# Five columns of one-hot keys in place of six, the middle column multiplied by halves

**Trace summary.** How to read it: one execution, slowest core, us unless ns; L and a number is a source line. 1 busy time by engine, 2 the same in 40 slices (tenths; PEclk the granted TensorE clock), 3 DMA queues, 4 the chain that set the end, 5 groups by cost and what they waited for, 6 DMA issues and landing times.

```text
span 617.8 us, 8546 instructions
## 1 busy us (share of the span) xinstructions
PE 579.7 (94%) x3090; PEld 330.3 (53%) x3090; DVE 335.4 (54%) x623; ACT 322.6 (52%) x577; POOL 285.7 (46%) x398
## 2 busy tenths in 40 slices
PE   4789999989999999999999999999999999999992
PEld 3566565554455455556555555655555654444451
DVE  5859999986478224336523234642323661243476
ACT  3558898886453444445444334633444543444364
POOL 5012222221402476764567664376566555656520
PEclk9978999999999999999999999999999999999996
DMA  6025976996000000000000000000000000000012
GB/s 171 15 61 119 125 130 129 123 131 68 1 1 2 1 0 1 0 1 0 2 2 0 1 0 1 1 0 1 0 2 0 2 1 0 1 0 1 0 49 60
DMA packets 32220, 18.55 MB, mean 30 GB/s; under 512 B 4657, under 2 KB 31256, under 8 KB 32176
## 3 DMA queue, kind: packets, MB, share of 16 engines
q1 hardware_dynamic: 29050, 13.91, 14.2%
q0 software_dynamic: 1856, 3.90, 3.4%
q10 hardware_dynamic: 1270, 0.16, 0.2%
HBM read 2.84 MB, written 1.60 MB: 7 GB/s over the span
## 4 chain that ended last, share of the span: by engine, by line
PE 75%; ACT 9%; DMA 8%; DVE 5%; issue 1%; SPq 1%; ACTq 0%; DVEq 0%
PE PS L800 40%; PE PS L777 9%; PE PS L781 9%; DMA A<-stage 7%; PE PS L612 5%; ACT spread L1019 5%; PE PS L788 4%; PE PS L787 4%; PE PS L717 3%; ACT stage L1007 1%; SPq L501 1%; DMA bmsg<-in_L_gnn_b_msg 1%; PE PS L708 1%; DVE parts L1182 1%; DVE hot_key L1350 1%
## 5 line engine op out<-in xcount | busy, mean ns | idle before, releaser
L571 POOL CAST ring<-A 128x896 f16<-128x896 uint8 (+8 forms) x324 | 249.5, 808 | 201.1 <-PE PS L800 185.4
L800 PE MATMUL PS<-ring,parts 128*128 128x448 f16 (+2 forms) x1372 | 270.7, 353 | 2.6 <-DVE parts L1182 1.9
L800 PEld LDWEIGHTS PS<-ring,parts 128*128 128x128 f16 x1372 | 133.6, 98 | 129.5 <-issue 10.5
L1400 DVE SCALAR_TENSOR_TENSOR pre_n<-PS,small,gate_r 128x448 f32<-128x448 f32 (+2 forms) x35 | 23.9, 684 | 207.2 <-PE PS L788 207.2
L1071 ACT ACTIVATE ring<-A 128x896 f16<-128x896 uint8 (+9 forms) x144 | 106.0, 773 | 0.1
L1054 ACT ACTIVATE gate_r<-PS,small 128x448 f32<-128x448 f32 (+2 forms) x35 | 22.2, 633 | 143.9 <-PE PS L781 143.9
L717 PE MATMUL PS<-spread,parts 128*128 128x448 f16 x294 | 72.3, 355 | 7.5 <-ACT spread L1019 7.3
L1019 ACT ACTIVATE spread<-A 128x1056 f16<-128x1056 uint8 (+1 forms) x75 | 70.4, 948 | 12.9 <-DMA A<-stage 12.9
L562 POOL DMA_DIRECT2D A<-stage x50 | 26.7, 535 | 100.9 <-ACT stage L1007 99.5
L708 PEld LDWEIGHTS PS<-hot_row,hot_key 128*128 128x128 bf16 x588 | 46.6, 127 | 22.3 <-ACT stage L1007 10.0
L777 PE MATMUL PS<-hT,wT 128*128 128x448 f32 (+2 forms) x140 | 58.5, 541 | 0.0
(11 more groups left out here) (152 smaller groups left out, 507.8 us busy)
## 6 DMA issues: line engine op xcount, KB each, us to landing
A<-stage SPq DMA_DIRECT2D x150, 66.0 KB, 3.8
A<-stage POOLq DMA_DIRECT2D x50, 66.0 KB, 3.6
out<-y SPq DMA_DIRECT2D x4, 256.0 KB, 2.4
y<-in_x SPq DMA_DIRECT2D x3, 256.0 KB, 6.3
y<-in_x SPq DMA_DIRECT2D x2, 384.0 KB
out<-y SPq DMA_DIRECT2D x2, 192.0 KB, 2.0
edges_dst<-in_dst SPq DMA_DIRECT2D x1, 195.3 KB
w_raw<-in_L_gnn_W_ih SPq DMA_DIRECT2D x1, 192.0 KB
```

Of the source, the lines that this page charges most:

```text
L571: last = nc.gpsimd.tensor_copy(to, data)
L800: mm = pe.matmul(PS[:, AGG_BANKS[(t * LEGS + b) % 2], 0:cols(t, b)], parts[:, k, part, :], ring[:, SLOT_OF[at_piece] % SLOTS, k % 2, 0:col ...
```

**Starting point.**

| what | before |
|---|---|
| median of 3 runs (lowest, highest) | 617.01 us (616.32, 618.32) |
| span of the profiled execution | 617.8 us |
| PE busy | 579.7 us (94%) |
| DVE busy | 335.4 us (54%) |
| ACT busy | 322.6 us (52%) |
| chain that ended last, by engine | PE 75%, ACT 9%, DMA 8%, DVE 5% |
| chain, line L1350 (one-hot keys) | 1% |
| issues of `stage` to `A` on SyncE | 150 of 66.0 KB, 3.8 us to landing |
| DVE idle before L1350 in all | 4.1 us |

**Computes.**

```python
row, col = src, dst
def step(h, _):
    messages = h[col] @ W_msg.T + b_msg
    agg = segment_sum(messages, row, num_segments=3125)
    gi, gh = agg @ W_ih.T + b_ih, h @ W_hh.T + b_hh
    r, z = sigmoid(i_r + h_r), sigmoid(i_z + h_z)
    n = tanh(i_n + r * h_n)
    return (1 - z) * n + z * h, None
h = scan(step, x, length=5)
out = layernorm(x + h)
```

**Modification.** A one-hot key array had six columns, with the middle column twice, each time with zeros for the other side's rows, and the columns interleaved. Now it has five, each laid out contiguously. The comparison on VectorE makes 1280 elements in place of 1536, with the compared key stored twice (DUP) so that the innermost run is two elements. TensorE multiplies the middle column in two matmuls of 64 rows each; that of side 1 comes after the other work of the pair's turn, just ahead of the next pair, and `counted` is signalled from there. The keys' zero fill on GpSimd falls away.

```diff
@@ -165,13 +165,13 @@
         AT_HOTS = counting.offset
         iota_high = counting.next("iota_high", [P, HIGH, DUP], BF16)[:, :, :]
         iota_low = counting.next("iota_low", [P, LOW], BF16)[:, :]
-        iota_key = counting.next("iota_key", [P, P, KEYS], BF16)[:, :, :]
-        hot_key = counting.next("hot_key", [P, HOTS, 2, P, KEYS], BF16)
+        iota_key = counting.next("iota_key", [P, P], BF16)[:, :]
+        hot_key = counting.next("hot_key", [P, HOTS, 2, COLS, P], BF16)
         hot_row = counting.next("hot_row", [P, HOTS, 2, COLS, CW], BF16)
 
         hot_high = counting.next("hot_high", [P, 2, PT * COLS, HIGH, DUP], BF16)
         hot_low = counting.next("hot_low", [P, 2, PT * COLS, LOW], BF16)
-        keyT = counting.next("keyT", [P, PAIRS, KEYS], BF16)
+        keyT = counting.next("keyT", [P, PAIRS, COLS, DUP], BF16)
         highT = counting.next("highT", [P, PAIRS * COLS, DUP], BF16)
         lowT = counting.next("lowT", [P, PAIRS * COLS, DUP], BF16)
         valT = counting.next("valT", [P, PAIRS * COLS, DUP], BF16)
...
@@ -698,17 +698,31 @@
             fast = pe.value_load(flag, min_val=0, max_val=1)
             with pe.If(fast == 1):
 
+                def add(p, side, c, rows, start=False, stop=False):
+                    slot = p // 2 % HOTS
+                    return pe.matmul(PS[:, COUNT_BANKS[p % 2], side * CW:(side + 1) * CW],
+                                     hot_key[rows, slot, p % 2, c, :], hot_row[rows, slot, p % 2, c, :],
+                                     start=start, stop=stop)
+
+
+
                 def count(p):
                     if p >= 2:
                         pe.wait_ge(*kept(p - 2))
                     pe.wait_ge(hots_ready, p // 2 + 1)
-                    slot = p // 2 % HOTS
-                    for side in sides(p):
-                        for n, c in enumerate(COLS_OF[side]):
-                            mm = pe.matmul(PS[:, COUNT_BANKS[p % 2], side * CW:(side + 1) * CW],
-                                           hot_key[:, slot, p % 2, :, 3 * side + n], hot_row[:, slot, p % 2, c, :],
-                                           start=(n == 0), stop=(n == 2))
-                    mm.then_inc(counted, 1)
+                    add(p, 0, MIDDLE, slice(0, HALF), start=True).then_inc(halves_added, 1)
+                    add(p, 0, 0, slice(0, P))
+                    mm = add(p, 0, 1, slice(0, P), stop=True)
+                    if len(sides(p)) == 1:
+                        mm.then_inc(counted, 1)
+                    else:
+                        add(p, 1, 3, slice(0, P), start=True)
+                        add(p, 1, 4, slice(0, P))
+
+                def count_rest(p):
+                    if len(sides(p)) == 2:
+                        pe.wait_ge(halves_added, p + 1)
+                        add(p, 1, MIDDLE, slice(HALF, P), stop=True).then_inc(counted, 1)
 
                 def both_parts(k, bank, moving):
 
...
@@ -731,6 +745,8 @@
                     return both_parts(k, LATE_BANK, late[:, k % LATE, :])
 
                 for p in range(PAIRS):
+                    if p:
+                        count_rest(p - 1)
                     count(p)
                     if X_SOONER + p < -(-KT // 4):
                         turn_nodes(X_SOONER + p)
...
@@ -987,10 +1003,11 @@
             act.wait_ge(distance_made, 1)
             nc.scalar.activation(apart_key[0:PAIRS, :, :], apart_key[0:PAIRS, :, :], ACT.Sign, scale=-1.0, bias=key_far[0:PAIRS, :],
                                  accum_out=matched).then_inc(matched_made, 1)
-            act.wait_ge(keys_zeroed, 1)
             act.wait_ge(slots_turned, KEY_AT + 1)
-            nc.scalar.activation(keyT[:, :, 0:2], turned(KEY_BANKS[0])[:, :, 0:2], ACT.Copy)
-            nc.scalar.activation(keyT[0:HALF, :, 2], turned(KEY_BANKS[0])[0:HALF, :, 2], ACT.Copy).then_inc(slots_kept, 1)
+            nc.scalar.activation(keyT[:, :, 0:MIDDLE, :], turned(KEY_BANKS[0])[:, :, 0:MIDDLE].unsqueeze(3).to_broadcast([P, PAIRS, 2, DUP]),
+                                 ACT.Copy)
+            nc.scalar.activation(keyT[0:HALF, :, MIDDLE, :], turned(KEY_BANKS[0])[0:HALF, :, MIDDLE].unsqueeze(2).to_broadcast([HALF, PAIRS, DUP]),
+                                 ACT.Copy).then_inc(slots_kept, 1)
             for u in range(LOWS_SOONER, SOONER):
                 high_part(0, u)
             act.wait_ge(flag_set, 1)
...
@@ -1325,11 +1342,11 @@
             dve.wait_ge(b_in, 32)
             nc.vector.tensor_tensor(brz, bih[:, 0:2], bhh[:, 0:2], ALU.add)
 
-            dve.wait_ge(keys_zeroed, 1)
             dve.wait_ge(slots_turned, KEY_AT + 1)
             turned = PS[:, KEY_BANKS[1], 0:COLS * PAIRS].rearrange("p (c n) -> p n c", c=COLS)
-            nc.vector.tensor_copy(keyT[:, :, 4:6], turned[:, :, 3:5])
-            nc.vector.tensor_copy(keyT[HALF:P, :, 3], turned[HALF:P, :, 2]).then_inc(keys_kept, 1)
+            nc.vector.tensor_copy(keyT[:, :, MIDDLE + 1:COLS, :], turned[:, :, MIDDLE + 1:COLS].unsqueeze(3).to_broadcast([P, PAIRS, 2, DUP]))
+            nc.vector.tensor_copy(keyT[HALF:P, :, MIDDLE, :],
+                                  turned[HALF:P, :, MIDDLE].unsqueeze(2).to_broadcast([HALF, PAIRS, DUP])).then_inc(keys_kept, 1)
             dve.wait_ge(lines_made, 1)
             dve.wait_ge(slots_kept, HIGH_AT + 1)
             high_and_low(0)
...
@@ -1347,8 +1364,11 @@
                     k, half = divmod(d, 2)
                     if d >= HOTS:
                         dve.wait_ge(counted, 2 * (d - HOTS) + 2)
-                    nc.vector.tensor_tensor(hot_key[:, d % HOTS, :, :, :], iota_key.unsqueeze(1).to_broadcast([P, 2, P, KEYS]),
-                                            keyT[:, 2 * d:2 * d + 2, :].unsqueeze(2).to_broadcast([P, 2, P, KEYS]), ALU.is_equal)
+                    nc.vector.tensor_tensor(
+                        hot_key[:, d % HOTS, :, :, :].rearrange("p h c (m d) -> p (h c) m d", d=DUP),
+                        iota_key.rearrange("p (m d) -> p m d", d=DUP).unsqueeze(1).to_broadcast([P, 2 * COLS, P // DUP, DUP]),
+                        keyT[:, 2 * d:2 * d + 2, :, :].rearrange("p n c d -> p (n c) d").unsqueeze(2).to_broadcast(
+                            [P, 2 * COLS, P // DUP, DUP]), ALU.is_equal)
                     if half == 0:
                         dve.wait_ge(factors_made, 3 * (k + 1))
                     n = 2 * COLS
```

More of the change, by code:

```diff
@@ L28 @@
 COLS = 5
-KEYS = 6
+MIDDLE = 2
 HIGH, LOW = 6, 22
@@ L308, in gnn_kernel @@
         ends_in, edges_in, w_msg_in, w_in = sem("ends_in"), sem("edges_in"), sem("w_msg_in"), sem("w_in")
-        tail_zeroed, zeroed, consts_made, keys_zeroed, lines_made = (
-            sem(n) for n in ("tail_zeroed", "zeroed", "consts_made", "keys_zeroed", "lines_made"))
+        tail_zeroed, zeroed, consts_made, lines_made = (
+            sem(n) for n in ("tail_zeroed", "zeroed", "consts_made", "lines_made"))
         prep_chain = sem("prep_chain")
@@ L324, in gnn_kernel @@
         hots_ready, counted, count_kept, last_kept = sem("hots_ready"), sem("counted"), sem("count_kept"), sem("last_kept")
+        halves_added = sem("halves_added")
         stored = [sem(f"stored{i}") for i in range(STAGED // PT)]
@@ L541, in _ @@
             nc.gpsimd.memset(key_far, P / 2).then_inc(consts_made, 1)
-            nc.gpsimd.memset(keyT[:, :, :], 0.0).then_inc(keys_zeroed, 1)
             nc.gpsimd.iota(iota_high.rearrange("p a d -> p (a d)"), pattern=[[1, HIGH], [0, DUP]], base=0,
@@ L547, in _ @@
                            allow_small_or_imprecise_dtypes=True)
-            nc.gpsimd.iota(iota_key.rearrange("p m c -> p (m c)"), pattern=[[1, P], [0, KEYS]], base=1,
+            nc.gpsimd.iota(iota_key, pattern=[[1, P]], base=1,
                            channel_multiplier=0, allow_small_or_imprecise_dtypes=True).then_inc(lines_made, 1)
```

**After the run.** The edit cost 2.6% of the run time.

The changed kernel takes 634.62 us (634.14 to 634.75) against 617.66 us of the kernel before on the same chip: a ratio of 1.0258, 95% interval 1.0226 to 1.029. It is 17 us slower, outside the range of the forecast.

The account below looks back on a forecast made before the run. It took VectorE to set the counting stage's pace until about 105 us, then SyncE's stores. Some 2 us saved less 0.6 us for the late signal gave about 1.3 us gained: 615.7 us, between 611.5 and 619.5 us.

Parts of the forecast that it names:

- VectorE's saving: Counting stage: 256 fewer elements save about 0.135 us in each of 50 comparisons, 6.7 us of VectorE.
- some 2 us left: Counting stage: about 1 us at its start plus part of 3.4 us from about 55 to 105 us.
- The limit of 4.34 us a tile: Counting stage, from about 105 us: SyncE's six stores a tile, 0.72 us each, set the pace.
- a delay of 0.5 to 1 us paid once at the start of the stage: Counting stage: counts signalled one turn later start copies and stores later, once and not per tile; 0.6 us in the sum.
- TensorE waits for others here: Counting stage: contiguous weights may load in less than 127 ns, but TensorE waits for others, so no gain was counted.
- The stated other way: Count-to-products loop: 0.2 us longer in some 20 tiles, 4 us lost less 1 us gained, 620 us; slower had chance 0.23.

**Why the prediction was wrong.**

The forecast was a gain of 1.3 us, 615.7 us; the kernel got 17 us slower. Point by point:

- **VectorE's saving was right in size, and it was given back as forecast, but wholly.** Expected: 0.135 us for each of 50 comparisons, most of it given back because the stores are no faster, and some 2 us left. Measured: 952 to 825 ns, 0.127 us. With the five columns alone (no late signal, and all 128 rows of the middle column multiplied on both sides, which counts the other side's edges too) the kernel took 618.21 us against 618.03 us before, a ratio of 0.9998 (0.9969 to 1.0027): at most 1.9 us gained. A tile's keys started every 3.67 us at first in place of 3.94, but over the stage a tile took 4.07 us in place of 4.10, and ScalarE waited 10.5 us for landed tiles between 60 and 140 us, before 9.2. The limit of 4.34 us a tile that the forecast read from SyncE's row was set too high: the stores followed at 4.07 us.
- **The step that failed, and the main cause: the late signal was taken as a delay of 0.5 to 1 us paid once at the start of the stage.** It costs about 11 us, spread over the first eight turns. With all rows on both sides, the late signal made 629.46 us of 618.21 us. In these turns, one to a pair, TensorE also makes the messages of the first step. With the late signal a pair's last matmul stands behind these messages, ScalarE's copy waits for it (2.38 us in a turn), the high part of the messages (their rounding to f16) stands behind the copy, the low part (the rest) behind that, and the next turn's messages need the low part. Work that ran side by side became one chain, and a turn took 3.68 us on average in place of 2.32 us. With the signal still late, but the high part moved ahead of the copy on ScalarE, a turn took 2.32 us again and the kernel 618.98 us in place of 629.46 us: cutting that chain gave 10.5 of the 11.3 us back. TensorE's granted clock, 0.50 while the chain lasted, is a part of this: raising it to 0.98 by matmuls that nobody reads took four turns from 13.27 to 10.94 us, and cutting the chain took them to 7.55 us.
- **The 64-row matmuls were not priced at all;** the prediction said that TensorE waits for others here. In the changed kernel the weight loads stand still for 0.37 us ahead of each pair's halves, a tile takes 4.38 us in place of 3.94, and TensorE sets the pace. Going from all 128 rows to halves, with the signal late in both, the time went from 629.46 to 634.62 us, some 5 us, and a tile from 4.02 to 4.38 us. When the second half gets a stretch of its own, at the end of its own turn, each pair takes 0.24 us more (5.33 us a tile, 648.6 us in all). The Trainium skill, TensorEngine Tiling (Array Packing), Key Properties, says that a change of the tiling mode drains the engine. The trace agrees with that: the 0.37 us stand where the matmuls go from 128 rows to 64, and from 60 to 140 us these loads stand still, with no other engine to wait for, 27.2 us in all with the halves and 1.1 us with all 128 rows.
- **The stated other way had the late signal lose time, but at the wrong place.** It was a longer loop from count through store and cast in each of 20 tiles, 4 us. With all rows and the late signal a tile did take 4.02 us rather than 3.94, but with the high part first, and the signal late in every tile, the time was that of the kernel before (ratio 1.0014, 0.9984 to 1.0044).

Put in one after another, the five columns, the late signal and the halves cost 0.2, 11.3 and 5.2 us. In another order the parts come out otherwise: taking the late signal away from the first eight pairs alone, with the halves kept, gave 628.15 us, 6.5 us less and not 11. A half in its own turn adds a second stretch of 64-row matmuls at the start, and TensorE counted as busy there without a gap from 30 to 50 us, at a granted clock of 0.50. How much of that kernel's remaining delay of 4.1 us at the first cast is the second stretch and how much the low clock was not tried.

**What to carry to other kernels.**

Before moving a signal later in one engine's program, list what stands behind the waiter in the waiter's own order: everything behind it gets the delay too, as the high parts did here, and if any of that feeds the work now ahead of the signal, parallel work turns into a chain paid in every turn. Look for such a place in the starting turns, which hold extra work, and not in the steady ones alone. And price matmuls of fewer rows by the gap that switching leaves, not by their rows: here the halves made a tile 0.36 us longer (4.02 to 4.38 us), and the shorter comparisons save 0.25 us a tile.

**What the runs showed of the hardware.**

- Weights of 128 rows laid out contiguously loaded in 98 ns on average, in place of 127 ns with a step of six elements. The kernel that shows it, with the five columns alone, took the same time as the one before (618.21 against 618.03 us).
- TensorE's granted clock was 0.50 (1.2 GHz) from 30 to 60 us with the late signal, when TensorE waited in each turn. Before the change it was 0.67, 0.84 and 0.91 in the three stretches of 10 us. Filling TensorE's idle time with matmuls that nobody reads raised it to 0.98 from 40 to 50 us, but the first cast came only 2.2 us sooner, where cutting the chain of waits brought it 9.4 us sooner, with the clock at 0.97: a low clock may mark a chain of waits and be only a part of its price.
- With each half in its own turn TensorE counted as busy for all of the 20 us from 30 to 50 us, at a granted clock of 0.50.
- Two matmuls of 64 rows among matmuls of 128 rows left 0.37 us ahead of each pair in which no weight load started (634.62 us in place of 629.46 us).
